# Layer 0 attention: the transfers of the turned maxima ahead of those that place high parts and remainders

**Profiler page.** One profiled execution on the slowest core, in us unless ns is written; L12 is line 12 of the kernel. 1 busy time (PEld: TensorE's weight loads), 2 busy tenths in 40 slices (PEclk: granted clock), 3 DMA queues, 4 the chain that ended last, 5 costly groups with the idle time before them and its releaser, 6 DMA issues. The chain is left out here.

```text
span 2278.1 us, 30505 instructions
## 1 busy us (share of the span) xinstructions
PE 1788.5 (79%) x9076; PEld 888.4 (39%) x9090; DVE 1653.8 (73%) x3703; ACT 986.0 (43%) x1947; POOL 764.2 (34%) x659
## 2 busy tenths in 40 slices
PE   3899999996556997569979837996656888739996
PEld 1444444442342335213344422325412333437775
DVE  2777777775656882489944866863568999779998
ACT  1334444442423662239841013661255666335552
POOL 2455555552030221300010131221015666434443
PEclk7899999997777997779988977997877998759998
DMA  4434344320004110321100032100010000020000
GB/s 128 96 93 94 87 97 95 92 70 21 8 22 129 44 38 2 123 88 37 37 3 0 1 122 69 44 23 5 17 39 18 0 0 0 13 81 1 0 0 19
DMA packets 98010, 105.64 MB, mean 46 GB/s; under 512 B 27650, under 2 KB 72196, under 8 KB 97252
## 3 DMA queue, kind: packets, MB, share of 16 engines
q1 hardware_dynamic: 97892, 104.18, 16.9%
HBM read 36.49 MB, written 19.92 MB: 25 GB/s over the span
## 5 line engine op out<-in xcount | busy, mean ns | idle before, releaser
L2214 ACT ACTIVATE l0a_core_probs<-bank 128x512 f32<-128x512 f32 x256 | 152.2, 598 | 193.1 <-PE bank L2128 186.5
L538 PE MATMUL bank<-stg_k_st,stg_q_st 48*128 48x512 bf16 (+3 forms) x768 | 171.8, 350 | 52.3 <-PEq L266 47.3
L2037 DVE TENSOR_REDUCE l0a_core_rowmax<-bank 128x1 f32<-128x512 f32 x256 | 169.2, 674 | 46.2 <-PE bank L2015 46.1
L1503 POOL TENSOR_TENSOR l3scan_hc<-l3scan_state,l3scan_c_sb 128x512 f32<-128x512 f32 x128 | 162.1, 1269 | 84.1 <-DVE l3scan_state L1485 77.9
L554 PE MATMUL bank<-stg_q_st,stg_k_st 64*128 64x512 bf16 (+3 forms) x768 | 166.0, 335 | 26.7 <-ACT l1a_core_probs L610 7.7
L1443 PE MATMUL bank<-l3scan_hc,ident 128*128 128x512 f32 x256 | 155.3, 698 | 29.5 <-DVE l3m_zs L1495 21.0
L591 DVE TENSOR_REDUCE l1f_core_rowmax<-bank 128x1 f32<-128x512 f32 x256 | 154.4, 671 | 10.3 <-PE bank L538 10.3
L2015 PE MATMUL bank<-l0a_core_k_hi,l0a_core_q_split 128*128 128x512 f32 x256 | 136.7, 543 | 29.8 <-DVE l0a_core_q_t L2034 17.1
L610 ACT ACTIVATE l1f_core_probs<-bank 128x512 f32<-128x512 f32 x256 | 138.0, 602 | 44.8 <-PE bank L554 41.5
L1485 DVE TENSOR_TENSOR_SCAN l3scan_state<-l3scan_decay,bank 128x512 f32<-128x512 f32 x128 | 154.1, 1209 | 1.5 <-ACT l3scan_decay L1465 1.5
L1765 POOL TENSOR_TENSOR l3e_hid_lo<-l3e_hid,l3e_hid_hi 128x512 fp32r<-128x512 f32 x72 | 100.8, 1400 | 136.3 <-DVE l3e_hid_hi L1756 136.3
(11 more groups left out here) (495 smaller groups left out, 4070.0 us busy)
## 6 DMA issues: line engine op xcount, KB each, us to landing
l0a_core_q_t<-l0a_core_q_t SPq DMA_DIRECT2D x128, 64.0 KB, 2.0
l0a_core_q_split<-l0a_core_q_hi SPq DMA_DIRECT2D x64, 128.0 KB, 2.3
l0a_core_q_max<-l0a_core_q_hi SPq DMA_DIRECT2D x64, 128.0 KB, 2.3
l0a_core_q_split<-l0a_core_q_rest SPq DMA_DIRECT2D x64, 128.0 KB, 2.4
l3g_w<-in_l3f_w SPq DMA_DIRECT2D x18, 256.0 KB, 5.6
l0a_core_k_t<-l0a_core_k_t SPq DMA_DIRECT2D x64, 64.0 KB, 2.0
l0a_core_k_lo<-l0a_core_k_rest SPq DMA_DIRECT2D x32, 128.0 KB, 2.3
stg_q_st<-l1a_q_scr SPq DMA_DIRECT2D x32, 96.0 KB, 2.5
```

The source lines that it names most:

```text
L538: nc.tensor.matmul(bank_of["m", n][:, 0:keys_to(qt)], q_st[g][half(r), j, qt * P:(qt + 1) * P], k_st[g][half(r), j, 0:keys_to(qt)], start= ...
L1503: nc.gpsimd.tensor_tensor(hc[n % HC_RING][:, :], state[n % RING][:, :], c_sb[n % RING][:, :], ALU.mult).then_inc(hc_done, 1)
L2037: ins = nc.vector.tensor_reduce(rowmax[p % 2][:, s:s + 1], src[:, :], AX.X, ALU.max)
L2214: nc.scalar.activation(probs[p % 2][:, kt, h, :], e_bank[(p + s + (s >= SUM_AT)) % 2][:, :], ACT.Exp, scale=scale).then_inc(exp_done, 1)
```

**Old kernel.**

- time, median of 3: 2283.61 us
- the profiled execution: 2279.79 us, span 2278.1 us
- busy share of the span: PE 79%, DVE 73%, ACT 43%, POOL 34%
- 150 to 200 us: busy us of 50: PE 45.46, DVE 36.04, ACT 18.95, POOL 29.33; granted clock 1.00
- transfers of the maxima (`q_max<-m_t`): x64, first issued at 65.8 us, last at 519.0 us, median 632 ns of the queue each
- high parts to `q_split` and to `q_max`: x64 each, 2.3 us from issue to landing (median)
- remainders to `q_split`: x64, 2.4 us from issue to landing

**Computes.**

```python
B, L, D = x.shape                       # 4, 512, 128
q = (x @ Wq).reshape(B, L, 16, 64)
k = (x @ Wk).reshape(B, L, 4, 64)
v = (x @ Wv).reshape(B, L, 4, 64)
q = q * cos + _rotate_half(q) * sin
k = k * cos + _rotate_half(k) * sin
qg = q.reshape(B, L, KV, G, DH)
attn = jnp.einsum('bqkgd,bskd->bkgqs', qg, k) * scale
attn = jax.nn.softmax(attn, axis=-1)
out = jnp.einsum('bkgqs,bskd->bqkgd', attn, v).reshape(B, L, H * DH)
return out @ Wo
```

**Patch.** Per unit, SyncE issues the two transfers of the turned maxima first; the transfers of the high parts, of the remainders and of the keys' remainders come after them. Nothing else differs: the same transfers, the same waits before each, the same buffers.

```diff
             def sp_unit(sp, b, p):
                 turn, rope, early = at(b, p, 1), at(b, p, 3), at(b, p, Q_SLOTS)
+                if is_real(turn):
+                    sp_maxima(sp, use_of(numbered(b, p), "turn", 0), turn)
                 if is_real(rope):
                     sp_place_high(sp, rope)
                     sp_place_low(sp, rope)
                     if keyed(rope):
                         sp_place_keys(sp, rope)
-                if is_real(turn):
-                    sp_maxima(sp, use_of(numbered(b, p), "turn", 0), turn)
                 if is_real(rope) and keyed(rope):
                     sp_values(sp, rope)
                 if is_real(early):
```

**After the run.** Change in run time: -0.76%.

The kernel after takes 2265.24 us (median of 6 runs, 2260.1 to 2270.34) against 2282.64 us for the kernel before in as many runs: a ratio of 0.9924, 95% interval 0.9905 to 0.9943, 17.4 us less. The two profiled executions have spans of 2264.5 and 2278.1 us, 13.6 us apart; single executions of one kernel differ by up to 10 us, so the difference of the medians is the better number.

The account below looks back on a forecast made before the run. TensorE was taken to be in front in Layer 0 attention, stopping for the maxima in every second pair. 17.6 us less about 1 us, written as 2283.6 - 17, gave 2266.6 us; predicted 2267 us, range 2260 to 2276.

Parts of the forecast that it names:

- The wait ends: At the score matmul opening every second pair, TensorE's wait for the maxima, 17.6 us over 14 times, ends.
- The price of the later placing: High parts and remainders go some 0.7 us later, with 0.9 us left before the next pair's first maximum matmul.
- The way to the other side: Delayed placing becomes the wait ending last, 31 pairs at about 0.7 us, 22 us against 17.6: 2288 us; slower: 0.03.
- The chain that comes up next: In Layer 0 attention another chain, ropes by GpSimd, comes up and takes about 1 us off the gain.
- The sum: Whole kernel: nearly the whole 17.6 us comes off, less about 1 us, written as 2283.6 - 17 = 2266.6 us.

**Why the prediction was right, and where it was not.**

**The main cause.** TensorE opens each unit with a score matmul that reads the row of maxima. In every second unit, where the keys' remainders are placed as well ("keyed"), that row was issued about 5.8 us after it was ready, behind eight other transfers, and landed 1.0 to 2.3 us after TensorE could have gone on. With the row issued first, 0.03 us after it is ready, these waits are gone, and the 14 units that begin behind such an issue took 189.5 us instead of 205.3: 15.8 us of the 17.4 us by which the medians differ. Put first in the keyed units alone, the kernel took 2265.26 us, as much as with the full change (2265.24 us); put first in the other units alone, it took 2280.91 us against 2282.85 us of the kernel before. So the cause is the place of the row in SyncE's queue in the keyed units. Beyond them the new order removed one wait of 0.56 us near the end, for 0.4 us. A further 1.2 us between the two traces lies in the first two units, where the granted clock was 0.75 before and 0.82 after; about 1.0 us of it also came at 0.80 in a kernel whose order there was that of before. The interval of the medians, 13 to 22 us, holds the 16.3 us that the traces give to the order.

**The wait ends: right.** The prediction read the wait of TensorE for the transfers as removable in full, since seven of the eight exponentials are enough for the next start. After the change the score matmul at 210.33 follows the maximum matmul at 210.10 without idle time. Moved the other way, behind the values too and so 0.92 us further back, the maxima made most of these units 0.9 to 1.0 us longer and the kernel 13.5 us slower.

**The price of the later placing: right.** It was put at 0.7 us later for high parts and remainders, hidden with 0.9 us left. The high parts are ready at 203.97 us and issued at 204.77, 0.8 us late; the second transfer of the remainders starts near 207.9 and with the 2.4 us to landing of the page is there at 210.3, 0.9 us before its reader at 211.21. By the length of the units nothing was paid: the units whose start never waited for the maxima are 15.36 us before and 15.37 us after. The keyed ones are no shorter either where the placing keeps its old time: with only the keys' transfers put behind the maxima, ten of 14 are 13.52 to 13.66 us, as with the whole change. How much more delay they would bear was not tried.

**The way to the other side: did not happen.** The prediction's rival was that the delayed placing becomes the wait that ends last, for 2288 us. It did not: 2265.24 us were measured.

**The chain that comes up next: wrong in its kind.** The prediction took off about 1 us because GpSimd's rope chain would come up. What came up is VectorE: the first maximum matmul of the next unit waits for the second rope product, which frees its bank, 0.15 to 0.28 us in 11 of the 14 keyed starts. TensorE's idle time ahead of the maximum matmuls put down to that product went from 46.6 us (18 times) to 50.1 us (31 times). The matmul follows the end of the product by the same 0.12 to 0.24 us in most pairs when the placed parts come 0.8 us sooner, so it is not they that it waits for. Why this distance is 0.05 us at the other starts is open.

**The sum: close, by errors that cancel.** It took the 17.6 us for 14 waits of every second pair and subtracted 1 (and wrote 17 where this gives 16.6). Two of the 14 are no such waits: 1.84 us stand at the very first start, whose transfers the change does not move, and 0.56 us near the end. The 12 others are 15.2 us, and their units became 13.1 us shorter, since the new wait for VectorE takes some 0.2 us each: 2.1 us and not 1. Against this, two keyed starts, whose 1.68 and 1.02 us of idle time the profile puts down to no transfer, were not in the 17.6 us, and gave 2.7 us. That makes 15.8 us, and with 0.4 us near the end 16.3 us from the order. 2266.6 us was forecast and 2265.24 measured. That the two lie so close is partly luck: the interval of the difference is 13 to 22 us.

Issue and landing add up: a row that is issued 0.03 us after it is ready has landed long before its reader, and one issued 5.8 us after it has not. The Trainium skill, page "DMA: Bandwidth & Descriptors", section "Anatomy of one DMA", gives a nearly constant setup and completion cost of about 2.0 us for a transfer, in a fit for transfers issued by GpSimd. The medians of 2.0 to 2.4 us in the page of the profile, for this stage's transfers of 64 and 128 KB issued by SyncE, agree with its size. The same section says that a semaphore wait of a transfer is served by the issuing sequencer before dispatch. The trace agrees: SyncE begins to issue the maxima 0.03 us after the copy that it waits for.

**What to carry to other kernels.**

An issue queue is an engine like the others: when a consumer waits for a transfer, compare the time at which its data were ready with the time at which it was issued, before looking at the transfer. Here 5.8 us lay between the two, and sorting the queue by who waits, with the transfer whose reader stands in front, and whose data are ready first, ahead of those whose readers come behind, cost nothing that the lengths of the units show. The price of a swap is the issuing time of what goes ahead (1.3 us for two transfers), to be held against the slack of those behind; and leave more margin than the median time to landing asks for.

**What was not expected of the hardware.**

- The landing of the same two small transfers is uneven: from the start of their issue to the matmul that they release it took 2.48 to 2.87 us in the 12 keyed waits of the kernel before, but 3.54 and 3.30 us in two pairs of the run with only the keys' transfers behind them. What makes some of them slow was not found.
- The issue is uneven as well: most transfers of high parts hold the queue for 0.60 us, but one of the kernel before held it for 1.70 us (at 148.36 us), and one each of two other runs for 1.68 and 1.69 us. In the kernel before the unit concerned waited 2.29 us for its maxima instead of some 1.15. One held it for 1.56 us after the change too (at 77.04 us), behind the maxima. With a margin of about nothing 4 of 14 units lost 0.4 to 1 us, by the issue or the landing; with the maxima issued about 7 us ahead of their reader none did.
- A transfer can cost the queue more than its own duration: the values' 0.69 us of issuing, with the gaps around them, moved what follows by 0.92 us.
